# Expert blocks with gate and up weights as the stationary operand, from three fixed buffers that GpSimd fills

## What was changed

Gate and up are computed with the weights stationary, in four products of 128 columns each, so that the inner index lands on partitions. The weights of block j are first copied from the table of all experts into buffer j % 3 of `WE`: blocks 0 and 1 by ScalarE, the others by GpSimd, which takes the copies of the wide weights in between (after blocks 6, 9 and 12). VectorE's product is written where the down projection reads it; the hidden transposes and their copy are gone.

```diff
+        WE = region(4096, 3072, "p (k w i) -> p k w i", k=3, w=2)
+            def bring_act(self, act, j, e):
+                act.wait_ge(*self.w_cp.at(3 * EXPERTS))
+                act.activation(WE[:, j % 3].rearrange("p w i -> p (w i)"),
+                               WALL[:, e, 0:2, :].rearrange("p w i -> p (w i)"), ACT.Copy).then_inc(self.we_act.sem, 1)
+            def bring_pool(self, pool, j, e):
+                if j >= 3:
+                    pool.wait_ge(*self.u_mm.at(j - 2))
+                pool.tensor_copy(WE[:, j % 3].rearrange("p w i -> p (w i)"),
+                                 WALL[:, e, 0:2, :].rearrange("p w i -> p (w i)")).then_inc(self.we_pool.sem, 1)
-            def gate_pe(self, pe, j, e):
+            def gate_pe(self, pe, j):
+                pe.wait_ge(*self.brought(j))
                 pe.wait_ge(*self.xgt.at(j + 1))
                 if j >= 2:
                     pe.wait_ge(*self.silu.at(j - 1))
-                pe.matmul(PS[:, j % 2, :], XGT[:, j % 3, :], WALL[:, e, 0, :], start=True, stop=True).then_inc(self.gate_mm.sem, 1)
+                for c in range(CH):
+                    m = pe.matmul(PS[:, j % 2, P * c:P * (c + 1)], WE[:, j % 3, 0, P * c:P * (c + 1)], XGT[:, j % 3, :],
+                                  start=True, stop=True)
+                m.then_inc(self.gate_mm.sem, 1)
...
             def mul_dve(self, dve, j):
...
-                    dve.wait_ge(*self.ht_mm.at(j - 1))
-                dve.tensor_tensor(HF[:, j % 2, :], PS[:, 2 + j % 2, :], SG[:, j % 2, :], ALU.mult).then_inc(self.mul.sem, 1)
-            def hidden_pe(self, pe, j):
...
-            def hidden_act(self, act, j):
...
+                    dve.wait_ge(*self.d_mm.at(j - 1))
+                dve.tensor_tensor(HT[:, j % 2].rearrange("p c t -> p (c t)"), PS[:, 2 + j % 2, :], SG[:, j % 2, :],
+                                  ALU.mult).then_inc(self.mul.sem, 1)
+            def down_pe(self, pe, j, e):
                 pe.wait_ge(*self.mul.at(j + 1))
...
+                self.bring_act(act, 0, e[0])
+                self.bring_act(act, 1, e[1])
                 self.block_act(act, 0)
...
-                pool.wait_ge(s_xg[0], 16)
-                pool.wait_ge(s_wide, 16)
-                for c in range(3):
-                    pool.tensor_copy(WQKV[:, c, :], WRAW[:, c, :]).then_inc(s_sep, 1)
+                pool.wait_ge(*self.w_cp.at(3 * EXPERTS))
+                pool.wait_ge(*self.map.at(8))
+                for j in range(2, BLOCKS):
+                    self.bring_pool(pool, j, e[j])
+                    if j in (6, 9, 12):
+                        pool.wait_ge(s_wide, 16)
+                        pool.tensor_copy(WQKV[:, j // 3 - 2, :], WRAW[:, j // 3 - 2, :]).then_inc(s_sep, 1)
```

More of the change, by code:

```diff
@@ L197, in decoder_kernel @@
         SG = PR[:, 0, :].rearrange("p (k t) -> p k t", k=2)
-        HF = PR[:, 1, :].rearrange("p (k t) -> p k t", k=2)
         HT = PT[:, 1].rearrange("p r q -> p (r q)").rearrange("p (n c t) -> p n c t", n=2, c=CH)
@@ L1288, in __init__ @@
                     Mark("gates_projected"), Mark("ups_projected"), Mark("silu_made"), Mark("hidden_made"))
-                self.ht_mm, self.ht, self.d_mm, self.ycp = (
-                    Mark("expert_hidden_transposed"), Mark("expert_hidden_copied"), Mark("downs_projected"), Mark("expert_output_copied"))
+                self.d_mm, self.ycp = Mark("downs_projected"), Mark("expert_output_copied")
+                self.we_act, self.we_pool = Mark("first_blocks_weights_brought"), Mark("blocks_weights_brought")
                 self.acc = Mark("expert_added")
@@ L1477, in block_act, with brought @@
                 act.activation(XGT[:, j % 3, :], PS[:, 6, 0:P], ACT.Copy).then_inc(self.xgt.sem, 1)
-            def gate_pe(self, pe, j, e):
+            def bring_act(self, act, j, e):
[7 more added lines that the diff above has]
+                                 WALL[:, e, 0:2, :].rearrange("p w i -> p (w i)")).then_inc(self.we_pool.sem, 1)
+            def brought(self, j):
+                return self.we_act.at(j + 1) if j < 2 else self.we_pool.at(j - 1)
+            def gate_pe(self, pe, j):
+                pe.wait_ge(*self.brought(j))
                 pe.wait_ge(*self.xgt.at(j + 1))
@@ L1482, in gate_pe, with up_pe @@
                     pe.wait_ge(*self.silu.at(j - 1))
-                pe.matmul(PS[:, j % 2, :], XGT[:, j % 3, :], WALL[:, e, 0, :], start=True, stop=True).then_inc(self.gate_mm.sem, 1)
-            def up_pe(self, pe, j, e):
+                for c in range(CH):
+                    m = pe.matmul(PS[:, j % 2, P * c:P * (c + 1)], WE[:, j % 3, 0, P * c:P * (c + 1)], XGT[:, j % 3, :],
+                                  start=True, stop=True)
+                m.then_inc(self.gate_mm.sem, 1)
+            def up_pe(self, pe, j):
                 if j >= 2:
                     pe.wait_ge(*self.mul.at(j - 1))
-                pe.matmul(PS[:, 2 + j % 2, :], XGT[:, j % 3, :], WALL[:, e, 1, :], start=True, stop=True).then_inc(self.u_mm.sem, 1)
+                for c in range(CH):
+                    m = pe.matmul(PS[:, 2 + j % 2, P * c:P * (c + 1)], WE[:, j % 3, 1, P * c:P * (c + 1)], XGT[:, j % 3, :],
+                                  start=True, stop=True)
+                m.then_inc(self.u_mm.sem, 1)
             def silu_act(self, act, j):
@@ L1549, in pe @@
                     if n == 8:
-                        fc.totals(pe, self.ht.at(n - 1))
+                        fc.totals(pe, self.mul.at(n - 1))
                     if n < BLOCKS:
-                        self.gate_pe(pe, n, e[n])
+                        self.gate_pe(pe, n)
                     if n == 9:
                         pe.wait_ge(*fc.thr.at(2))
-                    if n >= 1:
-                        self.hidden_pe(pe, n - 1)
                     if n < BLOCKS:
-                        self.up_pe(pe, n, e[n])
+                        self.up_pe(pe, n)
                     if n >= 1:
@@ L1577, in act @@
                 act.activation(pk[:, 1, :], pk[:, 0, :], ACT.Exp).then_inc(self.e2.sem, 1)
+                act.wait_ge(*self.map.at(8))
+                _, e = nc.values_load_multi_w_load_instructions(
+                    bi[0:1, 0, 0:2], engines=[mybir.EngineType.Activation], min_val=0, max_val=EXPERTS - 1,
+                    skip_runtime_bounds_check_because="a sum of seven comparisons, each 0 or 1")
+                self.bring_act(act, 0, e[0])
+                self.bring_act(act, 1, e[1])
                 self.block_act(act, 0)
@@ L1584, in act @@
                         self.silu_act(act, n)
-                    if n >= 1:
-                        self.hidden_act(act, n - 1)
                 wide.weights_copy(act, 0)
@@ L1623, in pool @@
                 self.scatter(pool, len(GROUPS) - 1)
-                pool.wait_ge(s_xg[0], 16)
-                pool.wait_ge(s_wide, 16)
-                for c in range(3):
-                    pool.tensor_copy(WQKV[:, c, :], WRAW[:, c, :]).then_inc(s_sep, 1)
+                pool.wait_ge(*self.w_cp.at(3 * EXPERTS))
+                pool.wait_ge(*self.map.at(8))
+                _, e = nc.values_load_multi_w_load_instructions(
+                    bi[0:1, 0, 0:BLOCKS], engines=[mybir.EngineType.Pool], min_val=0, max_val=EXPERTS - 1,
+                    skip_runtime_bounds_check_because="a sum of seven comparisons, each 0 or 1")
+                for j in range(2, BLOCKS):
[3 more added lines that the diff above has]
+                        pool.tensor_copy(WQKV[:, j // 3 - 2, :], WRAW[:, j // 3 - 2, :]).then_inc(s_sep, 1)
                 for k in range(3):
```

## What the kernel has to compute

```python
logits = x_flat @ gate_w.T
top_v, top_i = jax.lax.top_k(logits, K)                 # K = 2 of E = 8
probs = jax.nn.softmax(top_v, axis=-1)
one_hot = jax.nn.one_hot(top_i, E)
combine = jnp.einsum('tk,tke->et', probs, one_hot)
def body(acc, ws):
    wge, wue, wde, we = ws
    hidden = jax.nn.silu(x_flat @ wge.T) * (x_flat @ wue.T)      # 512 wide
    return (acc + we[:, None] * (hidden @ wde.T), None)
```

## Where the time went without the edit

| what | value |
|---|---|
| median of 3 runs | 417.45 us |
| profiled execution: time / span | 415.79 us / 414.0 us |
| busy over the span: PE, DVE, ACT, POOL | 86%, 60%, 47%, 40% |
| 150 to 190 us: PE, DVE, ACT, POOL busy | 39.89, 15.57, 15.67, 0.00 us of 40 |
| granted TensorE clock, 150 to 210 us | 1.00 |
| granted TensorE clock, 120 to 133 and 133.3 to 150 us | 0.62 and 0.90 |
| L807, later in the kernel: 256 matmul records of 128 columns, weights loaded for each | 34.0 us busy |
| L1494, ScalarE's SiLU of 128x512 | 597 ns |
| L1501, VectorE's multiplication of 128x512 | 692 ns |

### One profiled run, no edit

One profiled execution on the slowest core, in us unless ns is written; L12 is line 12 of the kernel. 1 busy time (PEld: TensorE's weight loads), 2 busy tenths in 40 slices (PEclk: granted clock), 3 DMA queues, 4 the chain that ended last, 5 costly groups with the idle time before them and its releaser, 6 DMA issues.

```text
span 414.0 us, 9493 instructions
## 1 busy us (share of the span) xinstructions
PE 356.3 (86%) x3534; PEld 244.1 (59%) x3534; DVE 250.4 (60%) x592; ACT 193.1 (47%) x407; POOL 164.2 (40%) x246
## 2 busy tenths in 40 slices
PE   3889999999862999999995874899999989999893
PEld 2556666667751566566664750756667566666572
DVE  1899988897552234432235666436555567887794
ACT  2466766665751443344331341333444335667441
POOL 1777666645564100000007743101222247463573
PEclk9999999998995899999997998699999999999897
DMA  7799700000651011111101100000000000000000
GB/s 205 239 310 307 255 2 2 2 3 26 202 163 51 13 41 37 44 33 40 36 23 38 39 24 4 2 2 2 2 2 2 2 2 2 2 2 2 1 27 25
DMA packets 35937, 22.93 MB, mean 55 GB/s; under 512 B 4142, under 2 KB 33846, under 8 KB 35766
## 3 DMA queue, kind: packets, MB, share of 16 engines
q1 hardware_dynamic: 34582, 19.63, 16.4%
q0 software_dynamic: 1024, 2.10, 1.7%
q10 hardware_dynamic: 288, 0.62, 0.5%
HBM read 14.60 MB, written 7.73 MB: 54 GB/s over the span
## 4 chain that ended last, share of the span: by engine, by line
PE 63%; DVE 17%; issue 6%; ACT 5%; POOL 4%; DMA 3%; SPq 1%; POOLq 0%; DVEq 0%; ACTq 0%
PE banks L425 7%; PE banks L1522 6%; PE banks L820 6%; PE banks L545 5%; PE banks L1483 5%; PE banks L1488 5%; PE banks L522 5%; PE banks L851 3%; DVE mx L399 3%; PE banks L807 2%; PE banks L1508 2%; PE banks L494 2%; PE banks L529 2%; PE banks L506 2%; DVE mx L892 2%
## 5 line engine op out<-in xcount | busy, mean ns | idle before, releaser
L669 POOL TENSOR_TENSOR KB<-KT,cst 128x512 f32<-128x512 f32 x48 | 49.3, 1048 | 7.4 <-DVE KT L629 5.6
L434 ACT ACTIVATE PT<-banks 128x512 f32<-128x512 f32 x64 | 34.9, 595 | 33.3 <-PE banks L425 32.3
L1645 POOL DMA_INDIRECT KB<-routed_rows,pos x16 | 15.9, 992 | 85.3 <-DMA routed_rows<-YS 81.3
L329 POOL TENSOR_SCALAR ve<-mv 128x1 f32<-128x1 f32 x40 | 10.6, 265 | 94.1 <-DVE mv L324 94.0
L1501 DVE TENSOR_TENSOR PR<-banks,PR 128x512 f32<-128x512 f32 x23 | 15.9, 692 | 50.5 <-PE banks L1488 41.4
L857 ACT ACTIVATE U<-banks 128x512 f32<-128x512 f32 x40 | 23.9, 597 | 41.3 <-PE banks L820 22.6
L399 DVE TENSOR_REDUCE mx<-banks 128x16 f32<-128x1024 f32 x32 | 38.7, 1209 | 6.1 <-PE banks L529 4.2
L425 PE MATMUL banks<-cst,PR 128*128 128x128 f32 x256 | 36.6, 289 | 6.5 <-POOL PR L886 6.5
L415 ACT ACTIVATE PR<-PR 128x1024 f32<-128x1024 f32 x32 | 33.8, 1057 | 3.4 <-DVE PR L409 3.2
L820 PE MATMUL banks<-WALL,XT 128*64 128x512 f32 x128 | 32.3, 611 | 3.6 <-DVE U L857 3.2
L425 PEld LDWEIGHTS banks<-cst,PR 128*128 128x128 f32 x256 | 29.1, 147 | 10.2 <-POOL PR L886 7.6
(11 more groups left out here) (182 smaller groups left out, 686.2 us busy)
## 6 DMA issues: line engine op xcount, KB each, us to landing
routed_rows<-zero SPq DMA_DIRECT2D x1, 4544.0 KB, 19.2
U<-in_L_ffn_wg_dram SPq DMA_DIRECT2D x8, 256.0 KB, 4.7
U<-in_L_ffn_wu_dram SPq DMA_DIRECT2D x8, 256.0 KB, 5.0
U<-in_L_ffn_wd_dram SPq DMA_DIRECT2D x8, 256.0 KB, 5.6
U<-in_L_attn_W_qkv_dram SPq DMA_DIRECT2D x1, 1536.0 KB, 22.7
XG<-routed_rows SPq DMA_DIRECT2D x23, 64.0 KB, 1.8
routed_rows<-YS SPq DMA_DIRECT2D x23, 64.0 KB, 1.6
cst<-shape_constants ACTq DMA_DIRECT2D x1, 537.0 KB, 4.7
```

The costliest lines, as they stand in the source:

```text
L434: act.activation(PT[:, n % 2, 4 * m:4 * m + 4, :].rearrange("p r q -> p (r q)"), PS[:, B_PT + m, :], ACT.Copy).then_inc(self.pt.sem, 1)
L669: pool.tensor_tensor(KB[:, n % 2, b], bc(KT[:, n % 2, b, :], 1, 8), bc(cst[:, C_HEAD:C_HEAD + 8], 2, SEQ), ALU.mult).then_inc(self.kb.sem, 1)
```

## Measured

Faster: a run takes 1.7% less time than it did.

The changed kernel takes 410.03 us (median of 10 runs, 406.08 to 416.28), the kernel before 417.3 us (10 runs, 414.24 to 422.33). The ratio is 0.9826, with a 95% interval of 0.9778 to 0.9875: faster by about 7 us, 1.7%; the interval does not settle whether it is more than 2%. Forecast were 418.0 us and no change.

What follows compares the result with a forecast made beforehand. TensorE was taken to bound the kernel: each step grows by 0.08 us (23 x 0.08 = 1.8 us), the loop's end saves 1.1 us, net about +0.7 us. Forecast 418.0 us, range 411 to 425.

Steps and rivals of the forecast that it cites:

- the price of eight products of 128 columns: Gate and up in TensorE's loop: eight 128-column records cost 1.12 us against 0.86, so 0.52 us a step more in all.
- The removed transposes: Hidden transposes on TensorE in each loop step: taking them away saves 0.44 us a step.
- the loop's end: After the last block: its transposes and their copy fall out of the chain, 0.45 + 0.61 = 1.1 us saved.
- the chain of waits stay on TensorE throughout: Expert loop: TensorE bounds every step, about 3.39 us before the change and 3.47 us after it.
- The copies: Weight copies should not show: GpSimd's about 1.55 us against a 3.47 us step, ScalarE's two, 2.1 us, in idle time.
- The way to faster: Gate and up: short products hide weight loads, cost 0.86 us, keep the 0.44; near 406 us; faster by over 2%: 0.10.

## Looking back

### Why the prediction was wrong

**The main cause of the gain is that TensorE's step in the expert loop became shorter, from 3.39 to 2.79 us.** Of the 0.60 us, 0.44 is the hidden transposes, which are gone, and 0.23 is the down projection, which fell from 1.12 to 0.89 us with no change to its products; gate and up together cost 0.06 more (0.89 each against 0.86). The loop fell from 81.1 to 72.7 us in the two traces, and the kernel by 7.3 us between the medians.

**The step that failed is the price of eight products of 128 columns.** The prediction took 1.12 us from the down projection and charged it to gate and up, 0.52 us a step more in all; measured were 0.06. It also left the down projection at 1.12. So it made a step 0.08 us longer where it became 0.60 shorter. Another product of this form in the kernel before, L807 with 256 records in 34.0 us, spoke for less and was not used: that is 1.06 us for eight with its stretches at the lower clock, and 0.99 where the granted clock was 1.00 (32 records in 3.96 us, 240 to 250 us). The 1.12 us was no price of the form: it held a wait of some 0.23 us that no idle time showed. In the kernel before, ScalarE's copy of the hidden block ended as the up products ended, and the first weight load could not begin before it (copy over at 152.65 us, load at 152.79, up products over at 152.83). With the transposes and their copy only moved forward in the kernel before, gate and up as they were, the same down group took 0.89 us (the whole kernel stayed within the noise, 416.38 against 417.26 us, as other waits took about half of the gain). The changed kernel's last down group, which has to wait, took 1.17.

The Trainium skill, in "TensorE: Matmul & The Clock Gate", section "Architectural detail: the array is 16× 32×32, not 1× 128×128", says that TensorE's queue can pull weight loads ahead of matmuls in flight. The trace agrees: loads begin 0.11 us ahead of their products, and eight pairs take 0.89 us where two products of 512 columns take 0.86.

**The removed transposes were sized rightly, the loop's end was not.** The 0.44 us a step is gone. At the loop's end the forecast took off 1.1 us for the last block's transposes and ScalarE's copy of them. Both are gone, but the last down group now waits for VectorE's copy of the block before it (0.30 us, and 0.25 behind it). From the end of the last but one down group to the last output copy it takes 2.07 us (209.53 to 211.60) where it took 2.70 (212.13 to 214.83), so 0.6 us were saved.

**The prediction missed what the shorter step would meet.** It had the chain of waits stay on TensorE throughout; in the changed kernel the chain leaves TensorE five times for loads of rows, and about 6 of some 14 us were given back to them. This chain of waits of the changed kernel shows how: a block's output copy, the store's issue, and behind it on the same queue a load of a later block's rows, which TensorE then waits for.

```profile
147.94 0.30 DVE YS L1539
148.26 0.36 SPq L1466
148.80 3.00 DMA XG<-routed_rows
151.85 0.33 PE banks L1472
```

The load goes out about 1.06 us after one block transpose (154.70 and 155.76 us in the trace after, 150.40 and 151.46 before) and is wanted by the next, a step later. With a step of 3.38 us that left 2.32 us, with 2.79 it leaves 1.73. The loads land 1.7 to 3.4 us after their issue, 1.9 in the median, so most were in time before and most are late now. The loads hardly became slower (the median was 1.8 us before): with six row buffers they landed after 1.7 to 3.5 us, 1.8 in the median, and TensorE waited for none inside the loop. The buffer itself was not what the load waited for. The load at 155.76 us fills the buffer of a block that was transposed at 144.95; it was held by its place on the queue, behind the store of an earlier block. Six buffers let it go ahead of two more stores; putting each load ahead of the store with four buffers was not tried. With six buffers the changed kernel took 403.05 us and its loop 66.7 us; the kernel before with six buffers took 416.74 us and its loop 80.3. So the change is worth 13.6 us of loop where rows come in time, as 22 steps of 0.60 us and the 0.6 us at the loop's end (13.8 us) would have it, and 8.4 us as it was made. Of the 6.0 us between the two loops of the changed kernel, 3.2 are idle time of TensorE and about 1.7 the transposes that show longer behind late rows; the rest was not traced further.

**The copies were judged rightly.** They were expected not to show. GpSimd took 1.04 us a copy instead of the 1.55 forecast, and without them, from the fourth block on, the kernel took 410.35 us against 410.03.

**The way to faster that the prediction named was the right one:** short products that hide their weight loads, near 406 us. It was set aside because the down rows spoke against it, and those rows were read as a price when they were a wait. Without the late rows it is 403 us (measured with six row buffers), and with them 410. That 410 lies only 1 us below the forecast's lower end of 411 is luck: an effect that the forecast did not have hides half of its error.

### What to carry to other kernels

Before a group's duration is used as the price of an instruction form, see whether the group's first weight load runs ahead of its first product: here a load that began with its product told of an operand that came late, though the engine showed no idle time. When a step of a pipelined loop becomes shorter, subtract it from every lead in the loop, here 2.32 us to 1.73 against a landing time of 1.9, before the saving is multiplied by the number of steps. See, too, what a load really waits for: here a store ahead of it on its queue, and not its buffer. Prefetch depth that is worth nothing before a change (ratio 1.0011) can be worth as much as the change itself after it (7 us).

### What the runs showed of the hardware

VectorE's tensor_scalar of 128x512 float32 took 1608 ns in the mean beside GpSimd's copies and 478 ns without them, while its multiplication with an operand in PSUM took 691 ns in both. The Trainium skill, in "GPSIMD Engine Reference", section "1. Specifications", says that GpSimd shares its SBUF interfaces with VectorE, with contention where VectorE's instruction is in a 2-port mode or has two inputs in SBUF. The two runs agree that one instruction is slowed and another is not; in which mode the tensor_scalar ran, they do not show.

GpSimd copied 128x1024 float32 in 1042 ns where the source is contiguous, and in 1550 ns before (1594 after) where the source takes every third element.
